# Attention on fp32r stacks in two row halves, with a third score bank, and low parts written by POOL

## The diff under test

The stacks hold float32 numbers read as fp32r instead of bf16. A query or key is two parts (high and low) instead of three, and a score is three products of parts (48 rows) instead of six. Two heads of a group lie at partitions 0 and up, the other two at partitions 64 and up. In the projection DVE no longer computes the remainder and the third part; POOL computes the one low part. The order of DVE's steps changes around it. In the attention ACT's scores ring over three PSUM banks, and the turned maxima take a turn in that ring; outputs keep one bank, and the turned outputs go through a slot of DVE's score banks. PE takes the score tiles in half steps between the tiles for ACT. The loads of a stack are cut into four pieces, of which two are issued in the middle of a group. The maxima are split in two steps instead of four.

```diff
-TERMS = ((0, 0), (0, 1), (1, 0), (0, 2), (2, 0), (1, 1))
+TERMS = ((0, 0), (0, 1), (1, 0))
 SROWS = DH * len(TERMS)
-MROWS = 3
+MROWS = 2
+HP = 2
+ROWS = P // HP
+HEAD_OF = (2, 0, 3, 1)
...
-        self.qst = sb("qst", [P, 2, 2, HG, HALF], BF16)
-        self.kst = sb("kst", [P, 2, HG, 2, HALF], BF16)
+        self.qst = sb("qst", [P, 2, 2, HG // HP, HALF], F32R)
+        self.kst = sb("kst", [P, 2, HG // HP, 2, HALF], F32R)
...
+    PIECE = HP * len(TERMS)
+    EARLY = 3 * PIECE
+    Q0, K0, K1, Q1 = range(PIECE), range(PIECE, 2 * PIECE), range(2 * PIECE, 3 * PIECE), range(3 * PIECE, 4 * PIECE)
+
+    def load(self, sp, b, hg, par, which):
+
         for n in which:
...
+            piece, r, hp = n // self.PIECE, n % self.PIECE // HP, n % HP
+            rows = slice(hp * ROWS + r * DH, hp * ROWS + (r + 1) * DH)
+            heads = slice(hg * HG + hp * (HG // HP), hg * HG + (hp + 1) * (HG // HP))
+            if piece == 1 or piece == 2:
+                sp.dma_start(self.kst[rows, par, :, piece - 1, :].bitcast(F32),
+                             self.ks_dram[TERMS[r][1], b, heads, :, (piece - 1) * HALF:piece * HALF].rearrange("j r s -> r j s"))\
+                    .then_inc(self.landed[par], 16)
...
-    rest = xn.rearrange("p k (h t) d -> p (k h) (t d)", h=2)
-    parts = sb("parts", [P, 2, 2, 3, BLK], BF16)
+    parts = sb("parts", [P, 2, 2, 2, BLK], F32R)
...
+            for hp in range(HP):
+                pool.memset(stacks.kst[hp * ROWS + ROWS // 2:(hp + 1) * ROWS, :, :, :, :].bitcast(F32), 1.0).then_inc(s_ones, 1)
+            pool.wait_ge(s_ones, HP)
...
+            def remainder(t, r, w):
+                pool.wait_ge(s_q1, t * 2 + (w + 1))
+                pool.tensor_tensor(parts[:, r % 2, w, 1, :], qr[:, r % 2, w, :], parts[:, r % 2, w, 0, :].bitcast(F32),
+                                   ALU.subtract).then_inc(s_q2, 1)
+
+            with pool.Fori(0, B) as b:
+                for r in range(4):
+                    for w in range(2):
+                        remainder(b * 4 + r, r, w)
...
-            def remainder(t, r, w):
-                dve.wait_ge(s_q1, t * 2 + (w + 1))
-                if not (isinstance(t, int) and t == 0):
-                    dve.wait_ge(s_q3, t * 2 + (w - 1))
-                dve.tensor_tensor(rest[:, w, :], qr[:, r % 2, w, :], parts[:, r % 2, w, 0, :], ALU.subtract).then_inc(s_r1, 1)
-
-            def third(t, r, w):
-                dve.wait_ge(s_q2, t * 2 + (w + 1))
-                dve.tensor_tensor(parts[:, r % 2, w, 2, :], rest[:, w, :], parts[:, r % 2, w, 1, :],
-                                  ALU.subtract).then_inc(s_q3, 1)
+            def qr_free(t, w):
+                if not (isinstance(t, int) and t < 2):
+                    dve.wait_ge(s_q2, t * 2 + (w - 3))
...
+                    qr_free(t, 0)
                     dve.tensor_tensor(qr[:, kb, 0, :], even_cos, odd_sin, ALU.add).then_inc(s_rope, 1)
+                    taken(t * 2)
+                    threshold(t * 2)
+                    candidate(t * 2 + 1)
+                    count_of(t * 2 + 1)
                     dve.wait_ge(s_prod, t * 4 + 4)
+                    qr_free(t, 1)
                     dve.tensor_tensor(qr[:, kb, 1, :], odd_cos, even_sin, ALU.subtract).then_inc(s_rope, 1)
-                    taken(t * 2)
-                    if before:
-                        remainder(t - 1, (r + 3) % 4, 0)
-                    threshold(t * 2)
-                    if before:
-                        remainder(t - 1, (r + 3) % 4, 1)
-                    candidate(t * 2 + 1)
-                    if before:
-                        third(t - 1, (r + 3) % 4, 0)
-                    count_of(t * 2 + 1)
-                    if before:
-                        third(t - 1, (r + 3) % 4, 1)
                     taken(t * 2 + 1)
                     threshold(t * 2 + 1)
...
+    M_AFTER = {(TURN_B + 1) * HG + HG - 1: 1, (TURN_A + 1) * HG + HG - 1: 0}
+    ITEMS = [item for n in range(UNITS * HG) for item in ([("max", M_AFTER[n])] if n in M_AFTER else []) + [("tile", n)]]
+    BANK = {item: n % 3 for n, item in enumerate(ITEMS)}
...
+                nb, nh = b + (r + 2) // 4, (r + 2) % 4
+                put_max(g, par, 1)
+                sp.wait_ge(st_ready, g * (UNITS * HG) + QT * HG)
+                stacks.load(sp, nb, nh, par, stacks.Q0)
+                sp.wait_ge(st_ready, g * (UNITS * HG) + (QT + QT // 2) * HG)
+                stacks.load(sp, nb, nh, par, stacks.K0)
                 put_max(g + 1, 1 - par, 0)
-
                 sp.wait_ge(st_ready, g * (UNITS * HG) + UNITS * HG)
-                stacks.load(sp, b + (r + 2) // 4, (r + 2) % 4, par)
-                put_max(g + 1, 1 - par, 1)
+                stacks.load(sp, nb, nh, par, stacks.K1)
+                stacks.load(sp, nb, nh, par, stacks.Q1)
                 sp.wait_ge(pv_done, g * UNITS + UNITS)
                 stacks.load_values(sp, bass.ds(g + 2, 1), par)
...
-                    n = g * (UNITS * HG) + (u * HG + j)
                     if j == 0 and u % QT == 0:
 
-                        pe.wait_ge(mrow_in[half], g * (16 * MROWS) + 16 * MROWS)
-
-                    if not (isinstance(g, int) and n < 2):
-                        pe.wait_ge(exp_done, n - 1)
-                    pe.matmul(ps[:, TB + j % 2, :], kst[0:SROWS + MROWS, par, j, kt // 4, kt % 4 * P:(kt % 4 + 1) * P],
-                              qst[0:SROWS + MROWS, par, half, j, :],
+                        pe.wait_ge(mrow_in[half], g * (16 * MROWS * HP) + 16 * MROWS * HP)
+
+                    bank_free(pe, g, ("tile", u * HG + j), last)
+                    rows = slice(j // HP * ROWS, j // HP * ROWS + SROWS + MROWS)
+                    pe.matmul(ps[:, TB + BANK[("tile", u * HG + j)], :], kst[rows, par, j % HP, kt // 4, kt % 4 * P:(kt % 4 + 1) * P],
+                              qst[rows, par, half, j % HP, :],
                               start=True, stop=True).then_inc(st_ready, 1)
                     yield
 
             def scores(g, par, s):
 
-                qt, j = s // HG, s % HG
-                n = g * (QT * HG) + s
+                qt, j = s // HG, HEAD_OF[s % HG]
+                rows = slice(j // HP * ROWS, j // HP * ROWS + SROWS)
+                n = g * SLOTS + slot_of(s)
                 if not (isinstance(g, int) and n < 2):
                     pe.wait_ge(max_done, n - 1)
                 for half in range(2):
-                    last = pe.matmul(ps[:, SB + 2 * (s % 2) + half, :], qst[0:SROWS, par, qt // 4, j, qt % 4 * P:(qt % 4 + 1) * P],
-                                     kst[0:SROWS, par, j, half, :], start=True, stop=True)
-                last.then_inc(s_ready, 1)
+                    last = pe.matmul(ps[:, SB + 2 * (slot_of(s) % 2) + half, :], qst[rows, par, qt // 4, j % HP, qt % 4 * P:(qt % 4 + 1) * P],
+                                     kst[rows, par, j % HP, half, :], start=True, stop=True)
+                    if half == 1:
+                        last.then_inc(s_ready, 1)
+                    yield
...
+                    halves = [tile for of in tiles for tile in [scores(*of)] * 2]
+
+                    def step(n):
+                        for tile in halves[n * len(halves) // 4:(n + 1) * len(halves) // 4]:
+                            next(tile)
+
                     next(ahead, None)
-                    for tile in tiles:
-                        scores(*tile)
+                    if u == TURN_B and not first:
+                        turn_outputs(g, 1, False)
+                    if u == TURN_A:
+                        turn_outputs(g + 1, 0, last)
+                    step(0)
                     next(ahead, None)
+                    step(1)
                     next(ahead, None)
+                    step(2)
                     outputs(g, par, turns, u)
-                    for _ in ahead:
-                        pass
-                    if u == 2 and not first:
-                        turn_outputs(g - 1, 1)
                     if u == TURN_B:
-                        if not first:
-
-                            pe.wait_ge(o_norm, g * 2)
-                        turn_max(g, 1)
-                    if u == QT + 2:
-                        turn_outputs(g, 0)
+                        bank_free(pe, g, ("max", 1), last)
+                        turn_max(g, 1, TB + BANK[("max", 1)])
                     if u == TURN_A and not last:
-                        pe.wait_ge(o_norm, g * 2 + 1)
-                        turn_max(g + 1, 0)
+                        bank_free(pe, g, ("max", 0), last)
+                        turn_max(g + 1, 0, TB + BANK[("max", 0)])
+                    next(ahead, None)
+                    step(3)
...
+                        if u == TURN_B + 1 and j == HG - 1:
+                            rows_of_max(g, 1, TB + BANK[("max", 1)])
+                        if u == TURN_A + 1 and j == HG - 1 and not last:
+                            rows_of_max(g + 1, 0, TB + BANK[("max", 0)])
```

(153 more changed lines are left out.)

57 lines of the change are left out of this document (28 added, 29 removed).

## The computation

```python
# x: (4, 1024, 256); 16 heads of 16
xn = layernorm(x)
q, k, v = (split_heads(xn @ W + b) for W, b in ((Wq, bq), (Wk, bk), (Wv, bv)))
q, k = rope(q), rope(k)
scores = einsum('bhnd,bhmd->bhnm', q, k) / sqrt(256)
attn = softmax(scores, -1) @ v                      # joined over heads, then @ Wo + bo
# experts: each of 8 takes the 1024 tokens with the highest routing probability
G, idx = top_k(softmax(xn @ Wr, -1).T, 1024)
h = gelu(xn[idx] @ W1 + b1);  X_e = (h @ W2 + b2) * G
out = x + attn @ Wo + bo + scatter_add(X_e, idx)
```

## Where the time went without the edit

| | before |
|---|---|
| measured, median of 3 | 1486.17 us (1486.1 to 1487.19) |
| profiled execution | 1491.41 us, span 1489.8 us |
| PE busy | 1324.6 us (89%) |
| DVE busy | 1102.0 us (74%) |
| ACT busy | 779.5 us (52%) |
| POOL busy | 502.3 us (34%) |
| mean granted TensorE clock | 0.945 |

### One profiled run, no edit

The page is one execution under the profiler, slowest core; times in us unless marked ns, Lnnn a source line. Parts: engine busy times, 40 slices in busy tenths (PEclk is TensorE's granted clock), DMA queues, the critical chain, the costliest instruction groups (busy, mean ns, idle before and its releaser), DMA issues. The chain is left out here.

```text
span 1489.8 us, 24488 instructions
## 1 busy us (share of the span) xinstructions
PE 1324.6 (89%) x7302; PEld 689.2 (46%) x7302; DVE 1102.0 (74%) x1619; ACT 779.5 (52%) x1335; POOL 502.3 (34%) x473
## 2 busy tenths in 40 slices
PE   5765636899999999999999999998789999999997
PEld 4543411222222222223222322222469889998897
DVE  6879996688888888888788888883366765577663
ACT  3613221477777777777777777777342342323320
POOL 2320006757666666600000000000244435444353
PEclk9878655899999999999999999999999999999999
DMA  5322356142454235421333133300562444434522
GB/s 171 113 39 93 106 138 110 33 73 58 68 82 73 63 61 86 73 35 23 50 43 42 16 50 50 42 9 1 165 217 45 104 111 92 88 73 102 114 29 29
DMA packets 109192, 110.69 MB, mean 74 GB/s; under 512 B 24017, under 2 KB 95452, under 8 KB 109152
## 3 DMA queue, kind: packets, MB, share of 16 engines
q1 hardware_dynamic: 86064, 88.53, 27.6%
q0 software_dynamic: 23088, 21.66, 8.9%
HBM read 67.00 MB, written 64.24 MB: 88 GB/s over the span
## 5 line engine op out<-in xcount | busy, mean ns | idle before, releaser
L1069 DVE TENSOR_REDUCE mx<-psum 128x1 f32<-128x1024 f32 x512 | 602.4, 1219 | 128.9 <-PE psum L931 127.6
L1043 ACT ACTIVATE pt<-psum 128x512 f32<-128x512 f32 x1024 | 568.0, 596 | 222.5 <-PE psum L919 217.9
L919 PE MATMUL psum<-qst,kst 99*128 99x512 bf16 x1024 | 338.0, 388 | 32.9 <-ACT pt L1043 20.0
L931 PE MATMUL psum<-kst,qst 96*128 96x512 bf16 x1024 | 277.0, 389 | 10.7 <-DVE mx L1069 6.8
L889 POOL DMA_INDIRECT slot_rows<-stage,where x256 | 250.6, 979 | 101.6 <-issue 68.8
L944 PE MATMUL psum<-pt,vgr 128*17 128x512 f32 x2048 | 272.9, 605 | 0.7 <-ACT pt L1043 0.7
L919 PEld LDWEIGHTS psum<-qst,kst 99*128 99x128 bf16 x1024 | 86.1, 97 | 382.4 <-ACT pt L1043 331.3
L1252 POOL COPY turn<-heads 128x256 f32 (+1 forms) x32 | 17.4, 551 | 444.6 <-PEq L1333 423.6
L931 PEld LDWEIGHTS psum<-kst,qst 96*128 96x128 bf16 x1024 | 97.0, 98 | 140.1 <-DVE mx L1069 35.3
L1376 PE MATMUL psum<-w_high,h_high 128*128 128x256 f32 x512 | 145.0, 283 | 0.0
L1376 PE MATMUL psum<-w_high,h_low 128*128 128x256 f32 x512 | 144.2, 282 | 0.0
(11 more groups left out here) (143 smaller groups left out, 1332.7 us busy)
## 6 DMA issues: line engine op xcount, KB each, us to landing
w<-in_W SPq DMA_DIRECT2D x16, 1024.0 KB, 6.9
qst<-q_parts SPq DMA_DIRECT2D x192, 64.0 KB
kst<-k_parts SPq DMA_DIRECT2D x96, 128.0 KB
rows<-slot_rows SPq DMA_DIRECT2D x8, 1060.0 KB, 5.8
q_parts<-parts SPq DMA_DIRECT2D x16, 384.0 KB, 2.7
k_parts<-parts SPq DMA_DIRECT2D x16, 384.0 KB, 3.4
vgr<-values SPq DMA_DIRECT2D x16, 272.0 KB, 2.4
stage<-xrow POOLq DMA_DIRECT2D x32, 132.5 KB, 2.5
```

The costliest lines, as they stand in the source:

```text
L919: pe.matmul(ps[:, TB + j % 2, :], kst[0:SROWS + MROWS, par, j, kt // 4, kt % 4 * P:(kt % 4 + 1) * P], qst[0:SROWS + MROWS, par, half, j, : ...
L931: last = pe.matmul(ps[:, SB + 2 * (s % 2) + half, :], qst[0:SROWS, par, qt // 4, j, qt % 4 * P:(qt % 4 + 1) * P], kst[0:SROWS, par, j, hal ...
L1043: act.activation(pt[:, u % 2, j, :], ps[:, TB + j % 2, :], ACT.Exp, scale=SCALE).then_inc(exp_done, 1)
L1069: dve.tensor_reduce(mx[:, qt // 4, j, qt % 4:qt % 4 + 1], ps[:, SB + 2 * (s % 2):SB + 2 * (s % 2) + 2, :] .rearrange("p b n -> p (b n)"), ...
```

## Expected

The prediction took DVE to become the attention's limit and to bound the projection. From 1486 us it took 78 us (attention) and 28 us (projection) and added 4 us (POOL's clearing): 1384 us, range 1352 to 1425 us.

## Timing with the edit

The kernel now needs 7.1% more time.

The changed kernel takes 1591.03 us (median of 4, 1585.63 to 1601.12), the kernel before 1486.68 us (median of 4, 1486.1 to 1487.8). The ratio is 1.0709, with a 95% interval of 1.065 to 1.0768: 7% slower.

What follows compares the result with a forecast made beforehand.

Steps and rivals of the forecast that it cites:

- PE needs 2.3 us of a unit, and DVE becomes the limit, 44 us a group: Attention: PE needs some 2.3 us of a unit, DVE limits at 41 us, with hand-over losses 44 us a group, from 48.9.
- 78 us forecast: Attention: 16 groups, each 4.9 us shorter, take away 78 us.
- Row halves side by side: Attention, PE: neighbouring score matmuls in different row halves run side by side, estimated at two thirds of their time.
- The projection: 24 us forecast: Projection: 28 us gained by taking passes off DVE, about 4 us given back by POOL's clearing.
- my 28 us: Projection: gain counted after losses, out of 44 us for four DVE passes removed in each of 16 pairs of halves.
- that allowance: Projection: part of the 44 us lost to PE at a granted clock of 0.63 and larger stores, leaving 28 us.
- POOL's clearing, 4 us: Projection: clearing more stack rows on POOL ahead of its first remainder gives back about 4 us.
- The rival, a less busy PE that loses its clock: Attention: at half clock PE's unit takes 4.6 us, a group 73 us; a third of groups gives about 1530 us; slower 0.05.

## Review

### Why the prediction was wrong

**The main cause of the slowdown.** A unit of the attention has four exponentials on ACT, two maxima on DVE and one product with the values on PE. The change issues the score tiles for the maxima in half steps, and cuts the second tile of each unit in two around the values product. The PSUM slot of this tile then goes round once a unit through a maximum on DVE (1.22 us, 1.28 us with the hand-over), half a tile (0.43 us), the values product (0.99 us) and the other half (0.56 us): 3.26 us in a plain unit, one in which no maxima or outputs are turned or copied, where the kernel before took 2.87 us. Taken for each of 256 units, these 0.39 us are an estimated 100 of the 113.6 us that the attention lost. With that one half step moved behind the product and nothing else changed, the unit took 2.59 us and the kernel 1414.7 us instead of 1591.0 us. With the changed kernel's order put alone into the kernel before, the unit took 3.23 us and the kernel 1539.9 us instead of 1485.6 us.

**"PE needs 2.3 us of a unit, and DVE becomes the limit, 44 us a group": the step that failed.** I added up each engine's work and took the largest sum as the unit. PE takes its instructions in program order, and the diff shows where the half steps stand, but I didn't follow one tile from DVE's release to DVE's next start. In the order of the change the maxima of 16 groups took 899.9 us, 56.2 us a group against 44 us forecast. With both halves behind the product they took 947.2 - 214.9 = 732.3 us, 45.8 us a group. That is near the forecast, but in part by luck, as it was PE that set the pace there, and not DVE: PE ran a plain unit in 2.59 us without a wait, 0.98 us for the product and 1.61 us for eight score matmuls that the forecast had at about 1.3 us, and DVE sat idle for PE 0.24 us of each unit. The exponentials, from first to last start, gained 63.7 us there of 78 us forecast. The Trainium skill, "TensorE: Matmul & The Clock Gate", part 3, "The mechanism", has matmuls start and end in strict program order. The traces agree: in none of the units shown does a tile pass the product ahead of it, though its slot has long been free.

**Row halves side by side: right, but the gain in the loop was spent.** With two heads at partitions 0 and up and two at 64 and up, the matmuls for DVE and ACT started in pairs 0.01 us apart (641.46 and 641.47 us in the kernel after). In the order of the change, with bf16 in both, the unit took 3.23 us on the old stacks and 3.04 us with row halves and the third bank; fp32r made that 3.26 us. With the whole second tile behind the product, the old stacks took 3.04 us a unit and the new ones 2.59 us. What the row halves give without the third bank wasn't measured.

**fp32r at the price of bf16: a smaller miss.** I left the type out. A weight load takes 0.19 us instead of 0.10 us, and half a tile in the loop 0.43 instead of 0.32 us. With the changed kernel's stacks turned to bf16 the unit fell to 3.04 us and the time to 1524.7 us.

**The projection: 24 us forecast, 14 us measured.** The first maximum came at 214.3 instead of 228.3 us. I took each of four passes off DVE as 0.69 us and POOL's pass as free for DVE. The passes had started 0.60 us apart, so four of them were 2.41 us of a pair of halves and not 2.75 us. One DVE addition in each pair now ran beside POOL's pass and took 1.51 us instead of 0.68 us (1.47 us from start to start, 0.87 us lost). And the passes had covered waits in the search's chain of small steps, of which 0.45 us a pair now stood bare. A pair so went from 8.01 us (151.31 to 159.32 us) to 6.93 us (162.79 to 169.72 us), a gain of 1.1 us where 2.75 us were forecast and my 28 us allowed for 1.75 us. I had put that allowance down to PE's low clock and the larger stores, but in the pair above DVE waits for neither. With the low parts computed on DVE, the addition took 0.69 us, two passes more filled the waits, and the first maximum came at 213.9 us.

The Trainium skill, "GPSIMD Engine Reference", section 1, "Specifications", says that GpSimd shares its SBUF interfaces with VectorE and contends with instructions that read two SBUF inputs. The trace agrees: the addition of two SBUF tiles doubled, while the products with one PSUM input kept their 0.74 us beside the same POOL pass.

**POOL's clearing, 4 us: right in number, by another way.** The first pair of halves began 4.1 us later (92.99 instead of 88.86 us). I expected POOL to be late for its first low part. But with the low parts on DVE, where POOL has none to compute, the first pair began as late (93.84 us). POOL clears the stacks earlier now, beside DVE's small copies, and these last until a clearing ends. First the kernel before, then the kernel after:

```profile
79.14 0.23 DVE L501 CAST group<-member 128x128 bf16<-128x128 f32 x1
```

```profile
77.67 7.10 POOL L414 MEMSET kst<- 32x4096 f32 x2
81.66 3.19 DVE L522 CAST group<-member 128x128 bf16<-128x128 f32 x1
```

PE waits for this cast before it starts the projection's matmuls. No run moved the clearing, so how much of the 4.1 us it is stays argued.

**The rival, a less busy PE that loses its clock: real, but small.** I gave it 5% and a third of the groups at half clock. The profile shows short stretches at half clock between full ones, and a mean of 0.97 between 330 and 1040 us. A 50 us window with a stretch of 17 us in it (granted 0.83) holds 52 or 53 exponentials, one at 1.00 57 to 60, so such a stretch costs about 5 us; there were three before 1090 us. It isn't independent: with both halves behind the product the mean clock from 300 to 1000 us was 1.00 with the same instructions, so the loss came with the order.

### What to carry to other kernels

Before an engine's work is summed up, follow one buffer slot round its whole loop in the program order of the engine that serves it: who frees it, what stands in front of the refill, and whether the refill is cut in two by something long. Here one half tile on the wrong side of a 1 us block turned a gain of 5% into a loss of 7%. A pass moved from DVE to POOL isn't free when DVE reads two SBUF operands beside it, and a pass taken off an engine gives back less than its time where it had covered waits.

### What the runs showed of the hardware

The granted clock fell to half in the middle of an attention in which PE was busy some 80 to 90% of the time. Four windows of the kernel after (PE, PEld, DVE, ACT, POOL busy, granted clock, DMA share, GB/s), and the turn of the outputs that stands ahead of the fall:

```profile
460.00:465.00 5.00, 4.08 (x25) 1.65 (x22) 3.75 (x4) 3.15 (x6) 2.89 (x4) 1.00 0.41 126
465.00:470.00 5.00, 4.69 (x21) 1.73 (x19) 2.85 (x5) 2.32 (x6) 2.81 (x5) 0.69 0.13 35
470.00:475.00 5.00, 5.00 (x17) 1.55 (x16) 2.65 (x4) 2.37 (x6) 3.86 (x4) 0.50 0.10 29
...
485.00:490.00 5.00, 4.63 (x30) 1.49 (x23) 3.20 (x4) 2.62 (x6) 3.35 (x4) 1.00 0.36 114
```

```profile
463.52 0.66 PE L984 MATMUL psum<-ident,osb 128*128 128x128 f32 x4
464.71 0.50 PE L958 MATMUL psum<-kst,qst 48*128 48x512 f32 x1 [0.54 <-DVE mx L1108]
```

The clock is 2.4 GHz at 1.00 and 1.2 GHz at 0.50. Every fall between 330 and 1060 us of this kernel begins about 3 us after such a turn, behind a unit of some 4.5 us in which PE waits more than in a plain one: the turns at 463.52, 661.69, 910.84 and 1054.03 us are followed by windows of 5 us at 0.69, 0.67, 0.50 and 0.74. Some twenty other turns like these, one in each half of a group, were followed by no fall, and why these four were stays open. PE was busy for 615 of the 700 us from 300 to 1000 us in this kernel, with a mean clock of 0.97. With both halves behind the product it was busy for 674 us at 1.00, and with bf16 stacks in the order of the change for 580 us at 0.96. The last group of the changed kernel, from 1130 to 1150 us, ran at 0.50 throughout.

Two fp32r matmuls in different row halves start together, but successive pairs lie 0.34 and 0.23 us apart (641.47, 641.81, 642.04 us), where bf16 pairs lie 0.23 and 0.22 us apart (643.47, 643.70, 643.92 us). I had not expected the type to tell here.
